# Reordering the first layer's programs on all engines of an eight-core graph stack

**Trace summary.** How to read it: one execution, slowest core, us unless ns; L and a number is a source line. 1 busy time by engine, 2 the same in 40 slices (tenths; PEclk the granted TensorE clock), 3 DMA queues, 4 the chain that set the end, 5 groups by cost and what they waited for, 6 DMA issues and landing times.

```text
span 303.7 us, 6225 instructions; the slowest of 8 cores (299.4 to 303.7 us)
## 1 busy us (share of the span) xinstructions
PE 240.5 (79%) x2245; PEld 149.9 (49%) x2245; DVE 172.5 (57%) x443; ACT 118.2 (39%) x305; POOL 28.6 (9%) x62
## 2 busy tenths in 40 slices
PE   4759669956573899998999996988679968883492
PEld 4426425643462867667475565877432224462330
DVE  3664737663513378986597236577635658745411
ACT  2231133123213355324322227799835537550100
POOL 4000307543301300000000000000000000000000
PEclk9577857998597569999999997799979999998579
DMA  6993000880000000000000000000039300000001
GB/s 178 310 343 121 0 11 3 138 141 2 0 3 0 0 0 3 0 2 2 0 5 0 2 0 3 0 2 3 1 115 285 154 0 0 4 0 0 2 2 40
DMA packets 2057, 14.26 MB, mean 47 GB/s; under 512 B 224, under 2 KB 224, under 8 KB 736
## 3 DMA queue, kind: packets, MB, share of 16 engines
q1 hardware_dynamic: 1872, 11.64, 12.0%
q0 software_dynamic: 144, 2.10, 4.1%
HBM read 15.57 MB, written 0.26 MB: 52 GB/s over the span
## 4 chain that ended last, share of the span: by engine, by line
PE 47%; DVE 9%; ACT 5%; issue 5%; DVEq 0%; ACTq 0%
PE ps L988 7%; PE ps L1196 7%; PE ps L1542 3%; PE ps L1533 3%; PE ps L216 3%; PE ps L1580 3%; PE ps L1152 3%; DVE Sel L1666 2%; PE ps L1176 2%; PE ps L1246 2%; ACT adjM L1333 2%; PE ps L980 2%; PE ps L1226 2%; PE ps L1256 2%; PE ps L1569 1%
## 5 line engine op out<-in xcount | busy, mean ns | idle before, releaser
L1333 ACT ACTIVATE adjM<-ps,nmax 128x128 f32<-128x128 f32 x64 | 22.7, 385 | 2.1 <-DVE nmax L1414 2.1
L988 PE MATMUL ps<-adjT,hn 128*64 128x256 f32 x192 | 22.6, 395 | 0.0
L1196 PE MATMUL ps<-Sel,p 128*64 128x512 bf16 x192 | 21.3, 380 | 0.0
L988 PEld LDWEIGHTS ps<-adjT,hn 128*64 128x64 f32 x192 | 14.0, 143 | 8.3 <-issue 1.9
L1246 PE MATMUL ps<-ident,adjM 128*128 128x128 f32 x64 | 11.0, 298 | 7.2 <-DVE adjM L1422 7.2
L664 ACT ACTIVATE ee<-zz,neg_one 128x640 f32<-128x640 f32 x8 | 6.6, 826 | 24.1 <-DVE zz L827 24.1
L1651 DVE SCALAR_TENSOR_TENSOR Sel<-Sel 128x512 f32<-128x512 f32 x16 | 10.4, 689 | 9.2 <-ACT Sel L1612 9.2
L1196 PEld LDWEIGHTS ps<-Sel,p 128*64 128x64 bf16 x192 | 10.6, 110 | 9.8 <-issue 0.6
L410 POOL TENSOR_TENSOR dd<-dd,beta 128x640 f32<-128x640 f32 x8 | 10.1, 1256 | 51.9 <-DVE beta L839 27.5
L833 DVE SCALAR_TENSOR_TENSOR ee<-ee,zz 128x640 f32<-128x640 f32 x8 | 10.8, 1349 | 6.9 <-ACT ee L664 6.9
L1333 ACT ACTIVATION_READ_ACCUMULATOR adjM<-ps,nmax 128x1 f32 x64 | 14.5, 226 | 0.0
(11 more groups left out here) (317 smaller groups left out, 486.8 us busy)
## 6 DMA issues: line engine op xcount, KB each, us to landing
adjT<-adj_t SPq DMA_DIRECT2D x8, 1024.0 KB, 13.1
adj<-adj_n POOLq DMA_DIRECT2D x1, 2048.0 KB, 16.8
w_s<-w SPq DMA_DIRECT2D x1, 1701.0 KB, 21.7
w_s<-w SPq DMA_DIRECT2D x1, 704.5 KB, 7.8
w_s<-w SPq DMA_DIRECT2D x1, 257.0 KB, 3.8
xs<-x SPq DMA_DIRECT2D x1, 256.0 KB, 3.6
out<-adj SPq DMA_DIRECT2D x1, 256.0 KB, 3.2
```

Source lines behind the costliest of these rows:

```text
L988: mm = nc.tensor.matmul(hid_in[a][half(par), :], hn[:, q, :], adjT[:, q, at:at + HALF // 2], start=False, stop=q == T - 1, skip_group_chec ...
L1196: mm = nc.tensor.matmul(bank[u][half(par), :], part[:, q, :], Sel[:, g0, :, :], start=i == 0 and j == 0, stop=i == TT - 1 and j == 2)
L1333: nc.scalar.activation(Pb[:, s % 2, par, i, :], bank[2 * (s % 2) + par][:, i * COLS:(i + 1) * COLS], ACT.Exp, bias=top_g[:, s, par, i:i + ...
```

**Old kernel.**

| what | before |
|---|---|
| time, median of 3 runs | 304.85 us |
| the profiled execution's own time | 305.3 us |
| its span on the slowest core (all cores) | 303.7 us (299.4 to 303.7) |
| PE busy | 240.5 us, 79% |
| DVE busy | 172.5 us, 57% |
| ACT busy | 118.2 us, 39% |
| POOL busy | 28.6 us, 9% |
| last instruction of the first layer ends | 96.3 us |
| PE busy from 27 to 92 us | 48.4 us of 65 |
| mean granted TensorE clock, slowest core | 0.869 |

**Reference program.**

```python
h = jnp.maximum(_layernorm(x), 0.0)            # x is (8, 1024, 64)
x = x + L0(h, H, adj, ...)                     # H is (1024, 64), adj is (1024, 1024)
x = x + L1(relu(layernorm(x)), adj, ...)       # three steps of message passing
x = x + L2(relu(layernorm(x)), adj, ...)       # attention over the graph, 8 heads
x = x + L3(relu(layernorm(x)), adj, ...)

def L0(h, H, adj, W, W_ind, a_node, a_gn, a_ge, fcW, fcb, av):
    h0 = h; h = h0 @ W
    s = leaky_relu(h @ a_node, 0.2)
    alpha = softmax(where(H.T > 0, s, -1e9), -1)              # edges over nodes
    agg = einsum('ben,bnf->bef', alpha, h)
    beta = sigmoid(node part + edge part)
    all_he = elu(beta * h + (1 - beta) * agg)                 # every node with every edge
    deg = maximum(adj.sum(-1), 1.0)
    industry = einsum('nm,bmf->bnf', adj / deg, h0 @ W_ind)
    he = elu(agg); se = tanh(he @ fcW + fcb) @ av
    coefs1 = softmax(where(H > 0, se, -1e9), -1)              # nodes over edges
    g = einsum('bne,benf->bnf', coefs1, all_he)
    pair = stack([industry, g]); coefs2 = softmax(tanh(pair @ fcW + fcb) @ av)
    return sum(coefs2 * pair)
```

**Change tried.** All edits lie in the first layer. The gathers are issued up to two tiles ahead of the steps that use them, with the differences moved ahead as well; the degree sums and neighbour products are put at other places of TensorE's program; GpSimd does four blends before its first weighing; the untaken branch and the reciprocal of the degrees move; the mixes of the pairs are interleaved with the slot sums. The two masks become a minimum with a limit (a huge number where there is an edge), so that a multiplication and an addition become one operation, and the limit for the nodes' mask is made by GpSimd at the start. TensorE does 18 unread matmuls at the start where it did 8, and 3 more behind the first transposes. In `group_mix` the first subtraction becomes a function of its own, `apart`; on ScalarE the second tanh of a pair becomes `share`. The diff is cut to its core:

```diff
+NO_LIMIT = 3e38
...
-    nc.gpsimd.memset(big[:, :], NEG_EDGE).then_inc(k_["const"], 1)
+    nc.gpsimd.memset(big[:, :], NEG_EDGE / 0.2).then_inc(k_["const"], 1)
...
+    eng.wait_ge(w0_in, 16)
+    nc.gpsimd.tensor_scalar(NN[:, :, :], h_nat, 0.0, NO_LIMIT, ALU.is_gt, ALU.mult).then_inc(k_["mask_n"], 1)
+    eng.wait_ge(k_["mask_n"], 1)
+    nc.gpsimd.tensor_scalar(NN[:, :, :], NN[:, :, :], NEG_EDGE, None, ALU.add).then_inc(k_["none_n"], 1)
...
+    for t in range(4):
+        blend(t)
+    for a in adj_in:
+        eng.wait_ge(a, 16)
+    eng.dma_start(adj16[:, :, :], adj_n).then_inc(adj16_in, 16)
+    weigh(0)
+    weigh(1)
+    for t in range(4, T):
+        blend(t)
+        weigh(t - 2)
+    weigh(T - 2)
+    weigh(T - 1)
...
+    def unread(n):
+        for _ in range(n):
+            nc.tensor.matmul(bank[7][:, 0:P], ones[:, :], ones[:, :], start=True, stop=True)
     eng.wait_ge(k_["ones"], 1)
-    for _ in range(8):
-        nc.tensor.matmul(bank[7][:, 0:P], ones[:, :], ones[:, :], start=True, stop=True)
+    unread(18)
...
     ln_tensor(eng, ln0, 4)
+    unread(3)
...
+    eng.wait_ge(k_["alpha_max"], 1)
+    nc.tensor.transpose(bank[5][0:1, 0:P], amax[:, :], ident[:, :]).then_inc(k_["top_p"], 1)
     eng.wait_ge(k_["const"], CONSTS)
     eng.wait_ge(k_["mask_t"], 1)
     nc.tensor.matmul(bank[6], ones2[:, :], MT[:, :], start=True, stop=True).then_inc(k_["count"], 1)
+    eng.wait_ge(k_["top_row"], 1)
+    nc.tensor.matmul(bank[5][:, P:P + 1], mrow[0:1, :, :].rearrange("p a e -> p (a e)"), neg_one[0:1, :],
+                     start=True, stop=True).then_inc(k_["top_n"], 1)
     eng.wait_ge(k_["mask_x"], 1)
     nc.tensor.matmul(bank[7], tri2[:, :], MX[:, :], start=True, stop=True).then_inc(k_["ranks"], 1)
...
     mm.then_inc(k_["agg"], 1)
+    degrees(1)
     eng.wait_ge(k_["rank_out"], 1)
     neighbours(0)
-    neighbours(1)
...
-    slot_scores(0, range(0, 2))
+    slot_scores(0).then_inc(k_["small_g"], 1)
     eng.wait_ge(k_["he"], 1)
     nc.tensor.transpose(bank[6][0:F, 0:P], he[:, :], ident[:, :]).then_inc(k_["heT_p"], 1)
-    slot_scores(0, range(2, TT)).then_inc(k_["small_g"], 1)
     gathered(0)
     eng.wait_ge(k_["heT_v"], 1)
     nc.tensor.matmul(bank[6][:, P:2 * P], c["fc"][0:F, 0:P], heT[:, :], start=True, stop=True)\
         .then_inc(k_["edge_z"], 1)
-    degrees(1)
+    eng.wait_ge(k_["small_gv"], 2)
+    eng.wait_ge(k_["flags"], 1)
+    gathered(1)
+    need = more_flag(eng)
     eng.wait_ge(k_["tanh"], 1)
     nc.tensor.matmul(bank[6][:, 2 * P:2 * P + E], c["av"], th_e[:, 0:E], start=True, stop=True)
     nc.tensor.matmul(bank[6][:, 3 * P:3 * P + 1], th_e[:, :], c["av"][:, 0:1], start=True, stop=True)\
         .then_inc(k_["se"], 1)
-    eng.wait_ge(k_["small_gv"], 2)
-    eng.wait_ge(k_["flags"], 1)
-    gathered(1)
-    need = more_flag(eng)
+    neighbours(1)
+    degrees(2)
+    degrees(3)
     neighbours(2)
+    gathered(2)
+    eng.wait_ge(k_["scored"], 1)
     eng.wait_ge(k_["g_s"], 2)
-    eng.wait_ge(k_["scored"], 1)
-    slot_scores(1, range(TT)).then_inc(k_["small_s"], 1)
+    slot_scores(1).then_inc(k_["small_s"], 1)
     neighbours(3)
-    gathered(2)
-    if_more(eng, need, more_tensor)
-    degrees(2)
     gathered(3)
-    degrees(3)
     neighbours(4)
-    gathered(4)
     eng.wait_ge(k_["deg_out"], 1)
     transpose_back(bank[5], deg4).then_inc(k_["deg_t"], 1)
+    gathered(4)
     neighbours(5)
+    if_more(eng, need, more_tensor)
+    eng.wait_ge(k_["deg_n"], 1)
+    for j in range(T):
+        tt, par = divmod(j, 2)
+        mm = nc.tensor.matmul(bank[5][half(par), columns_of(tt)], rdeg[:, j:j + 1].to_broadcast([P, F]),
+                              ident[:, :], start=True, stop=True)
+    mm.then_inc(k_["rdeg_p"], 1)
     neighbours(6)
+    gathered(5)
+    neighbours(7)
...
-    gathered(5)
     eng.wait_ge(k_["small_sv"], 2)
+    eng.wait_ge(m_["done"], 1)
     summed(0)
-    eng.wait_ge(k_["deg_n"], 1)
-    for j in range(T):
-        tt, par = divmod(j, 2)
-        mm = nc.tensor.matmul(bank[5][half(par), columns_of(tt)], rdeg[:, j:j + 1].to_broadcast([P, F]),
-                              ident[:, :], start=True, stop=True)
-    mm.then_inc(k_["rdeg_p"], 1)
-    neighbours(7)
     gathered(6)
-    eng.wait_ge(k_["rdeg_s"], 1)
-    summed(1)
     eng.wait_ge(k_["ind_out"], 1)
     for par in range(2):
         nc.tensor.matmul(bank[(4, 7)[par]], c["fc"][:, par * P:(par + 1) * P], indT[:, :],
                          start=True, stop=True).then_inc(k_["ind_pre"], 1)
     gathered(7)
-    eng.wait_ge(k_["ind_tanh"], 2)
-    for par in range(2):
-        nc.tensor.matmul(bank[4][half(par), :], nav[:, :], th_i[:, par, :], start=True, stop=False,
-                         skip_group_check=True)
+    eng.wait_ge(k_["rdeg_s"], 1)
+    summed(1)
     def before_mix(tt):
         eng.wait_ge(k_["gT"], tt + 1)
+        if tt >= 1:
+            eng.wait_ge(k_["tanh_g"], tt)
...
     def difference(tt):
         eng.wait_ge(k_["tanh_g"], tt + 1)
+        if tt >= 1:
+            eng.wait_ge(k_["dif_tanh"], tt)
 ...
+    eng.wait_ge(k_["ind_tanh"], 2)
     before_mix(0)
+    for par in range(2):
+        nc.tensor.matmul(bank[4][half(par), :], nav[:, :], th_i[:, par, :], start=True, stop=False,
+                         skip_group_check=True)
+    before_mix(1)
     difference(0)
-    before_mix(1)
+    summed(2)
     difference(1)
     back(0)
-    summed(2)
     before_mix(2)
+    summed(3)
     difference(2)
     back(1)
-    summed(3)
-    back(2)
     before_mix(3)
     difference(3)
+    back(2)
     back(3)
...
-    nc.scalar.activation(NT[:, :], MT[:, :], ACT.Identity, bias=big[:, :], scale=-NEG_EDGE)\
+    nc.scalar.activation(NT[:, :], MT[:, :], ACT.Identity, bias=big[:, :], scale=NO_LIMIT)\
         .then_inc(k_["none_t"], 1)
-    eng.wait_ge(k_["proj"], 1)
     for b0 in (0, 2):
+        eng.wait_ge(k_["proj"], b0 // 2 + 1)
...
-    eng.wait_ge(k_["mask_n"], 1)
-    nc.scalar.activation(NN[:, :, :], MN[:, :, :], ACT.Identity, bias=big[:, :], scale=-NEG_EDGE)\
-        .then_inc(k_["none_n"], 1)
...
     slot_exp(0)
+    slot_exp(1)
+    eng.wait_ge(k_["deg"], 1)
+    nc.scalar.activation(deg4[:, :], bank[5], ACT.Copy).then_inc(k_["deg_out"], 1)
     eng.wait_ge(k_["scored"], 2)
     for t in range(T):
         nc.scalar.activation(sc[:, t, :], sc[:, t, :], ACT.Exp, bias=nmx[:, t:t + 1],
                              accum_out=zacc[:, t:t + 1]).then_inc(k_["sums_e"], 1)
-    if_more(eng, need, more_scalar)
     eng.wait_ge(k_["small_sv"], 3)
     nc.scalar.activation(ex2[:, 1, :, :], ex2[:, 1, :, :], ACT.Exp).then_inc(k_["small_sexp"], 1)
-    for t in range(1, 3):
-        slot_exp(t)
-    eng.wait_ge(k_["deg"], 1)
-    nc.scalar.activation(deg4[:, :], bank[5], ACT.Copy).then_inc(k_["deg_out"], 1)
+    slot_exp(2)
+    if_more(eng, need, more_scalar)
+    eng.wait_ge(k_["rdeg_p"], 1)
+    nc.scalar.activation(rdegT[:, :], bank[5], ACT.Copy).then_inc(k_["rdeg_s"], 1)
     slot_exp(3)
     slot_exp(4)
...
+    def share(tt):
         eng.wait_ge(k_["dif"], tt + 1)
         nc.scalar.activation(cT[:, columns_of(tt)], bank[4][:, columns_of(tt)], ACT.Tanh, scale=0.5)\
             .then_inc(k_["dif_tanh"], 1)
-    slot_exp(5)
     group_out(0)
     for par in range(2):
         eng.wait_ge(k_["ind_pre"], par + 1)
         nc.scalar.activation(th_i[:, par, :], bank[(4, 7)[par]], ACT.Tanh, bias=c["fcb"])\
             .then_inc(k_["ind_tanh"], 1)
+    slot_exp(5)
+    group_out(1)
+    group_tanh(0)
     slot_exp(6)
-    group_out(1)
     slot_exp(7)
-    for tt in range(TT):
-        if tt >= 2:
-            group_out(tt)
-        group_tanh(tt)
+    share(0)
+    group_tanh(1)
+    group_out(2)
+    share(1)
+    group_tanh(2)
+    group_out(3)
+    share(2)
+    group_tanh(3)
+    share(3)
...
     eng.wait_ge(k_["s"], 1)
-    st.did(nc.vector.tensor_tensor(LG[:, :], bank[5], MT[:, :], ALU.mult))
+    eng.wait_ge(k_["none_t"], 1)
+    st.did(nc.vector.tensor_tensor(LG[:, :], bank[5], NT[:, :], ALU.min))
     st.wait()
     st.did(nc.vector.scalar_tensor_tensor(LG[:, :], LG[:, :], 0.2, LG[:, :], ALU.mult, ALU.max))
     st.wait()
-    eng.wait_ge(k_["none_t"], 1)
-    st.did(nc.vector.tensor_tensor(LG[:, :], LG[:, :], NT[:, :], ALU.add))
-    st.wait()
     nc.vector.tensor_reduce(amax[:, :], LG[:, :], X, ALU.max).then_inc(k_["alpha_max"], 1)
+    eng.wait_ge(k_["top_p"], 1)
+    nc.vector.tensor_reduce(mrow[0:1, :, :], bank[5][0:1, 0:P].rearrange("p (a e) -> p e a", a=2).unsqueeze(1)
+                            .to_broadcast([1, 2, E, 2]), X, ALU.max).then_inc(k_["top_row"], 1)
     eng.wait_ge(k_["count"], 1)
     nc.vector.scalar_tensor_tensor(MX[:, :], bank[6], 0.0, MT[:, :], ALU.is_equal, ALU.max)\
         .then_inc(k_["mask_x"], 1)
...
     diff(1)
+    eng.wait_ge(k_["none_n"], 1)
     eng.wait_ge(k_["se"], 1)
+    nc.vector.tensor_tensor(sc[:, :, :], NN[:, :, :],
+                            bank[6][:, 2 * P:2 * P + E].unsqueeze(1).to_broadcast([P, T, E]),
```

(156 more changed lines are left out.)

**After the run.** New time over old: 0.9423, so faster.

The changed kernel took 288.14 us (median of 4 runs, 286.99 to 291.12) against 306.17 us for the kernel before in 4 runs. The ratio is 0.9423, with a 95% interval of 0.9371 to 0.9475. It is 18.0 us faster. Among the runs further down, one of the five with the branch early and two of the four with 8 unread matmuls fell in a slower state of the chip, in which cores of one die run longer at a lower clock; the ratios leave these out, the medians do not.

What follows compares the result with a forecast made beforehand. The first layer was taken as bound by handovers in fixed order, not one engine. Terms 4.7 + 9 + 3 + 3.5 - 1.5 = 18.7 us, off 304.85, gave about 286 us, between 279 and 294.

Steps and rivals of the forecast that it cites:

- The opening: Ahead of the first blend: one VectorE pass gone, earlier maximum, faster score matmul; 4.7 us saved, first blend near 27.3 us.
- That the layer is bound by handovers and not by one engine, and that the later layers stay: First layer: handovers in fixed order set its time; later layers untouched, their 208 us should stay.
- The warm-up matmuls: Start of TensorE's program: longer warm-up should let the 2.04 us score matmul run at about half its time.
- The pipeline: First blend to last weighing: savings of 9 and 3 us, less 1.5 us for the branch, net 10.5.
- 9 us from gathering ahead: Before GpSimd's third blend, idle 11.7 us: gathering and differencing ahead of second scores and untaken branch wins 9 us.
- 3 from the last gather: Last difference waits 4.9 us for its gather behind the industry matmuls; indT comes earlier, so about 3 us go.
- 1.5 back for the branch: Untaken branch, passed at different moments by TensorE and VectorE: its stall can be paid twice, 1.5 us lost.
- The end of the layer: Last weighing to layer's end: interleaving the mixes cuts 16.1 us to 12.6, 3.5 us less.
- The feared end: First layer: TensorE becomes its limit at the lower clock, delaying every difference; time stays near 302 us; within 2% 0.05.

Runs made afterwards that it cites:

- the opening alone: Kernel before with only the unread matmuls (18 and 3), masks by a minimum, projections in halves and row maximum ahead of the rank work: 302.94 us, ratio 0.9894.

**Why the prediction came out near, and which of its terms did not.**

The forecast was 286 us with 279 to 294 around it; the kernel took 288.14 us, against 306.17 before. The main cause is that the first layer's engines wait less for one another, at two places. First, the stretch from the first blend to the last weighing fell from 47.5 to 39.0 us (median of the cores), and for that the place of the untaken branch, behind the fourth and fifth gathers, is needed: with the branch put back ahead of the fourth gather that stretch was 47.7 us and the kernel took 295.8. Second, from the last weighing to the layer's end it fell from 16.1 to 9.0 us, because the slot sums no longer stand behind the mixes: with the old order of mixes that stretch was 17.8 us and the kernel took 298.9. The opening gave 2.3 us more. TensorE also ran faster: its granted clock from the first blend to the layer's end was 0.90, where it was 0.80, and with the branch early 0.79. How much of the gain is this clock and not the order itself is not separated.

- **That the layer is bound by handovers and not by one engine, and that the later layers stay.** This held. VectorE was busy 172.5 and then 171.9 us on the slowest core, and the rest of the span moved from 207.2 to 206.0 us. But TensorE now comes near to being that one engine: it was busy for 71% of the time from the first blend to the layer's end, and is for 82%.
- **The opening, forecast at 4.7 us.** The mechanism was right, the size too large: the first blend came 2.3 us earlier in the median, and with the opening alone the kernel took 302.9 us, 3.0 less than the kernel before beside it. The 4.7 were read from one core whose first blend started at 32.0 us, the latest of all (30.0 to 32.0). That core gained 4.1 us; the others had less to gain. In the median VectorE had the row maximum (`namax`) 3.2 us earlier, 15.2 for 18.4, and about 1 us of that was lost again ahead of the first blend; why is open.
- **The warm-up matmuls.** The score matmul fell from 2.04 to 1.10 us as forecast. With 8 instead of 18 and 3 unread matmuls the first blend started 1.0 us later in the median.
- **The pipeline: 9 us from gathering ahead, 3 from the last gather, and 1.5 back for the branch, net 10.5.** Measured: 8.5 us. But the reason and the share were misjudged. The forecast said that the third blend waited 11.7 us because its gather stood behind the second scores and the branch. In the kernel before, TensorE did this gather ahead of its branch and ended it at 41.3 us; the difference that reads it began at 46.0, behind VectorE's own branch (2.85 us) and the slot weights' steps. On all cores 4.4 to 5.4 us passed so. The forecast also treated the new place of the branch as a loss of 1.5 us. The run with the branch early shows the opposite: with the third gather, its difference and the third blend still ahead of the branch, nothing of the 8.5 us was left. TensorE stood 5.7 to 6.3 us at the branch, twice as long as in the kernel before, and every engine behind it ran dry. A late branch with the old order of gathers was not tried, so how much the gathering ahead is worth by itself, and how much the branch's place, stays open.
- **The end of the layer, forecast at 3.5 us.** The mechanism was right and the size half: 7.1 us (16.1 to 9.0). The forecast named the alternation of mixes and sums, and priced too low what the sums lost by it: in the old order the third and fourth sums began 1.7 and 8.4 us after the last weighing was done (81.9 and 88.6 us against 80.2, slowest core). Now the fourth begins 1.1 us after it. From there to the layer's end it was 7.8 us and is 7.9 to 8.0, so all of the gain is the earlier sum.
- **The slowest core.** The forecast took all cores as alike. The metric is the slowest, and the cores' ends of the layer spread over 10.1 us after the change (72.4 to 82.5), over 3.9 before (92.4 to 96.3). The median span fell by 19.2 us (302.0 to 282.8), the time by 18.0. On the slowest core a small VectorE operation took 4.34 us, and VectorE's idle time at the branch was 5.18 us, 2.1 to 3.9 on the others. Without that operation the latest core ended the layer at 78.9 us and the kernel took 286.5 us.
- **The feared end, near 302 us, with TensorE as the limit at its lower clock.** It did not come: the third blend waited 5.8 us and not longer, and the granted clock from the first blend to the layer's end rose from 0.80 to 0.90 (over the whole span, 0.863 to 0.886 on the cores became 0.896 to 0.921). With the branch early it was 0.79, the gathers behind the branch took 1.78 us instead of 1.06, and even then the kernel took 295.8 us.

So the sum of 18.7 us was near the measured 18.0 because its errors cancel: 2.4 and 2.0 us too much in the opening and the pipeline, 3.6 too little at the end, and 1.2 us that the later layers gave; of the 19 us which that makes for a median core, the slowest core lost about 1. That the time came out near is in part luck.

The third gather, TensorE's step behind the branch, and the third difference in the kernel before, then its third and fourth sums, all on its slowest core:

```profile
39.55 1.78 PE L514 MATMUL ps<-G,sel 64*128 64x64 bf16 x30
...
43.89 1.93 PE L464 MATMUL ps<-adjT,ones 128*32 128x512 f32 x8 [2.56 <-issue]
...
45.98 0.81 DVE L819 TENSOR_TENSOR dd<-hW,ps 128x640 f32<-128x640 f32 x1
...
81.90 3.49 PE L565 MATMUL ps<-ident,ee 128*64 128x128 f32 x40
...
88.56 2.40 PE L565 MATMUL ps<-ident,ee 128*64 128x128 f32 x40
```

**What to carry to other kernels.**

Look at what stands in an in-order program between the last input's arrival and the work that needs it: here sums that were ready stood behind a chain of small mixes, and moving them out gave 7 us without touching an operation. Pass a big untaken branch when the other engines have gathered work in hand and the engine would wait anyway. Where an engine waits for another, look for what held up the last link: here a gather was blamed that had been done for 4.7 us, while VectorE stood at its own branch. Read the marks of all cores, before and after, as a stall that strikes one core in eight can set the time of the chip.

**What the runs showed of the hardware.**

- **A branch that is not taken over a long body costs microseconds.** Idle time with nothing to wait for, right behind it: VectorE 1.55 to 5.18 us (2.08 to 7.28 with 8 unread matmuls), TensorE 2.33 to 2.67 us in the kernel before and 5.68 to 6.31 with the branch early. The Trainium skill ("Advanced Engine Details and Errata", section "Control Flow Timing") gives about 108 ns for a compare-and-branch. The idle time here is over ten times that, and the measurement decides. Why TensorE's was twice as long in one place stays open. VectorE's was longest where GpSimd's 2 MB load had begun; with the load later it was 2.06 to 2.38 us on all cores.
- **GpSimd can shut out a tiny VectorE operation over several of its own operations, but not always.** The operation on 128x8 numbers began at 44.86 us and ended at 49.20; GpSimd issued its load at 44.67 and ended its third operation at 49.17. The Trainium skill ("SBUF — State Buffer", section "Who interferes with whom") states that VectorE's `tensor_scalar` can need a pair of ports that it shares with GpSimd, and that whoever issues first has the pair for the whole instruction while the other is fully blocked. This trace agrees that it is blocked, and the wait lasted longer than one instruction: through the issue and three operations back to back. When the load was issued later, the operation took 1.18 us on all eight cores: it began 0.1 us into a GpSimd operation and ended with it, though the next GpSimd operation followed at once. With the branch early it took 1.2 us on three cores and 2.5 to 2.6 on five. What decides whether it is let in between two operations stays open.
- **A few tenths of a us decide it.** The same operation took 0.17 us on the seven cores where it began before GpSimd's issue or at most 0.06 us behind it, and 4.34 us where it began 0.19 us behind. With the shorter warm-up, which changes nothing there but the timing, it began 0.28 to 0.62 us behind the issue on five cores of eight, and took 3.9 to 4.3 us.
